# Half copies of b_stack, batch 1's first products by output chunk, and two evictions ahead of a scaling in the last stage

**Trace summary.** How to read it: one execution, slowest core, us unless ns; L and a number is a source line. 1 busy time by engine, 2 the same in 40 slices (tenths; PEclk the granted TensorE clock), 3 DMA queues, 4 the chain that set the end, 5 groups by cost and what they waited for, 6 DMA issues and landing times.

```text
span 296.8 us, 3377 instructions
## 1 busy us (share of the span) xinstructions
PE 280.6 (95%) x1320; PEld 192.2 (65%) x1320; DVE 201.7 (68%) x197; ACT 137.7 (46%) x129; POOL 24.3 (8%) x32
## 2 busy tenths in 40 slices
PE   7999999999999999999999999999998999999960
PEld 3667454368888888888888888888884344444420
DVE  3872023298789497596197197286936999999990
ACT  3243020255326328326325435435004999999760
POOL 1180000000000000000000000000000045323000
PEclk9999999999999999999999999999999999999996
DMA  6999999994498000997940000002964039999997
GB/s 235 397 423 418 413 409 399 388 439 169 183 433 375 0 1 0 339 449 267 360 144 0 0 0 0 0 0 59 401 250 141 1 57 264 277 304 300 318 423 320
DMA packets 11627, 69.42 MB, mean 234 GB/s; under 512 B 1392, under 2 KB 1392, under 8 KB 6656
## 3 DMA queue, kind: packets, MB, share of 16 engines
q1 hardware_dynamic: 9728, 59.79, 52.0%
q0 software_dynamic: 1296, 9.44, 12.4%
q10 hardware_dynamic: 592, 0.04, 0.1%
HBM read 52.49 MB, written 26.21 MB: 265 GB/s over the span
## 4 chain that ended last, share of the span: by engine, by line
PE 78%; DMA 8%; ACT 5%; DVE 5%; issue 2%; SPq 1%; DVEq 0%; ACTq 0%
PE ps L1141 48%; PE ps L1189 13%; PE ps L1025 6%; DMA y<-in_w 5%; PE ps L1035 3%; PE ps L1005 3%; DMA y<-in_x 3%; PE ps L1111 2%; ACT y L534 2%; PE ps L1057 1%; DVE resid_last L886 1%; DVE resid_four L886 1%; ACT scaled L569 1%; DVE part_lo L620 1%; ACT scaled L572 1%
## 5 line engine op out<-in xcount | busy, mean ns | idle before, releaser
L1141 PE MATMUL ps<-part_hi,layer_hi 128*128 128x512 f32 x208 | 81.1, 390 | 0.0
L1141 PE MATMUL ps<-part_lo,layer_hi 128*128 128x512 f32 x208 | 81.0, 389 | 0.0
L1141 PE MATMUL ps<-part_hi,layer_lo 128*128 128x512 f32 x208 | 80.9, 389 | 0.0
L1189 PE MATMUL ps<-y_q,w_q 128*128 128x512 bf16 x248 | 54.6, 379 | 1.1 <-ACT scaled L540 0.6
L728 DVE TENSOR_REDUCE tile_max<-y (+1 forms) x28 | 33.7, 1214 | 28.1 <-ACT y L472 28.1
L1141 PEld LDWEIGHTS ps<-part_hi,layer_hi 128*128 128x128 f32 x208 | 39.1, 188 | 8.3 <-issue 0.3
L1141 PEld LDWEIGHTS ps<-part_hi,layer_lo 128*128 128x128 f32 x208 | 39.0, 188 | 8.2
L1189 PEld LDWEIGHTS ps<-y_q,w_q 128*128 128x128 bf16 x248 | 23.5, 98 | 32.2 <-issue 3.2
L1141 PEld LDWEIGHTS ps<-part_lo,layer_hi 128*128 128x128 f32 x208 | 39.1, 188 | 7.8
L462 ACT ACTIVATE part_hi<-y 128x2048 fp32r (+1 forms) x13 | 24.8, 1911 | 25.5 <-PE ps L1141 22.1
L620 DVE TENSOR_TENSOR part_lo<-y,part_hi 128x2048 fp32r<-128x2048 f32 x15 | 34.3, 2288 | 2.6 <-ACT part_hi L425 1.6
(11 more groups left out here) (146 smaller groups left out, 264.0 us busy)
## 6 DMA issues: line engine op xcount, KB each, us to landing
y<-in_x SPq DMA_DIRECT2D x6, 2048.0 KB, 11.9
y<-in_w SPq DMA_DIRECT2D x2, 4096.0 KB, 25.7
out<-y POOLq DMA_DIRECT2D x8, 1024.0 KB, 10.2
y<-in_w SPq DMA_DIRECT2D x3, 2048.0 KB, 33.8
y<-in_w SPq DMA_DIRECT2D x4, 1024.0 KB, 11.6
y<-in_x SPq DMA_DIRECT2D x3, 1024.0 KB, 14.3
out<-in_x SPq DMA_DIRECT2D x3, 1024.0 KB, 24.1
resid_four<-in_x SPq DMA_DIRECT2D x1, 2048.0 KB, 9.5
```

Source lines behind the costliest of these rows:

```text
L1141: last = pe.matmul(ps[:, first_bank + c, :], w_part, x_part[h][:, k, :], start=(k == 0 and w_part is w_hi and x_part is part_hi), stop=(k ...
L1189: last = pe.matmul(ps[:, BANKS[j] + h, :], w_q[:, k, P * j:P * (j + 1)], y_q[par][:, k, N * h:N * (h + 1)], start=(k == 0), stop=(k == KC ...
```

**Starting point.**

| | before |
|---|---|
| median of 3 runs | 298.74 us |
| profiled execution | 298.52 us, span 296.8 us |
| TensorE (PE) busy | 280.6 us, 95% |
| VectorE (DVE) busy | 201.7 us, 68% |
| ScalarE (ACT) busy | 137.7 us, 46% |
| TensorE's share of the chain that ended last | 78% |

**Computes.**

```
# x: (8, 1024, 512) f32, cond: (8, 512); RANK = 8
ae    = layernorm(cond) * g + b
h     = gelu(ae @ w1 + b1)
xw    = h @ w2 + b2                        # (8, 2*512*8)
x_a, x_b = split(xw, 2)                    # each (8, 512, 8)
layer = base[None] + einsum('bdr,bkr->bdk', x_a, x_b)
y     = x + einsum('btc,bco->bto', x, layer)
# feed-forward part in fp8 (e4m3), one scale for all of y, one for the weight
y_q, w_q = quant_fp8(y), quant_fp8(weight) # scale = 448 / max|.|
out   = x + bf16((y_q @ w_q.T) * unscale + bias)
```

**Change tried.** Three edits. Stack 0's copies into b_stack are made in two halves of columns, on ScalarE with batch 1's x copy between them; other PSUM banks receive the spread factors, TensorE's order of the spreads is mixed with one piece of u_half, and the waits in front of the correction follow. Batch 1's first pass goes output chunk by output chunk (by_chunk), ScalarE copies the second part of x ahead of its second split, and VectorE does split_u(1) earlier. In the last stage's first tile TensorE finishes output chunks 0 and 1 ahead of 2 and 3, and ScalarE evicts them ahead of scale_y(2, 0).

```diff
--- before.py
+++ after.py
@@ -13,6 +13,7 @@
 SIDES = 2
 SLICES = SIDES * RANK
 QUAD = 32
+LEFT, RIGHT = slice(0, N // 2), slice(N // 2, N)
 COLS = P // QUAD
 GROUPS = RANK // COLS
 PIECES = ((0, 0, KC), (1, 0, KC), (2, 0, 2), (2, 2, 2), (3, 0, 2), (3, 2, 1), (3, 3, 1))
@@ -130,7 +131,7 @@
         H_BANK = 5
         ps_h_t = ps[:, 4, 0:KC * B].rearrange("p (k b) -> p k b", k=KC)
         PRODUCT_BANK = 6
-        HI_BANK, LO_BANK = ((4, 5), (4, 2)), ((0, 1), (5, 3))
+        HI_BANK, LO_BANK = ((4, 5), (2, 7)), ((0, 1), (1, 3))
         TURN_BANK = 4
         U_BANK = (0, 6)
         ps_maxima = ps[:, 4, 0:P]
@@ -445,9 +446,9 @@
                 act.wait_ge(u_mm, h + 1)
                 act.activation(u_hi[h], ps[:, U_BANK[h], :], ACT.Copy).then_inc(u_hi_ready, 1)
 
-            def keep_b(s):
+            def keep_b(s, cols=slice(0, N)):
                 act.wait_ge(factor_hi_mm, STACKS + s + 1)
-                act.activation(b_stack[0:2 * QUAD, s, :], ps[0:2 * QUAD, HI_BANK[1][s], :], ACT.Copy)\
+                act.activation(b_stack[0:2 * QUAD, s, cols], ps[0:2 * QUAD, HI_BANK[1][s], cols], ACT.Copy)\
                     .then_inc(stack_hi, 1)
 
             def split_x(b, h, par):
@@ -500,21 +501,22 @@
             act.activation(a_turned, ps[:, TURN_BANK, :], ACT.Copy).then_inc(turned, 1)
             keep_u(0)
             keep_product(1)
-            for s in range(STACKS):
-                keep_b(s)
+            keep_b(0, LEFT)
 
             act.wait_ge(x_in[1], 16)
             act.wait_ge(y_mm, 2)
             act.wait_ge(u_mm, 1)
             keep_x_part(1, 0, first_k_hi[1])
+            keep_b(0, RIGHT)
+            keep_b(1)
             keep_u(1)
 
             act.wait_ge(first_summed, 1)
             act.wait_ge(y_mm, 3)
             act.activation(layer_hi[:, :, 0:P], layer_sum[0][:, :, 0:P], ACT.Copy).then_inc(first_hi_ready, 1)
+            keep_x_part(1, 1, x_hi)
             act.wait_ge(layer_summed, 1)
             act.activation(layer_hi[:, :, P:2 * P], layer_sum[0][:, :, P:2 * P], ACT.Copy).then_inc(layer_hi_ready, 1)
-            keep_x_part(1, 1, x_hi)
             split_layer(1, 1)
             batch(1, 1)
             batch(2, 0)
@@ -547,9 +549,9 @@
                                ACT.Identity, bias=bias_col[:, j:j + 1], scale=unscale).then_inc(ffn_ready, 1)
 
             def second(t):
-                if t == 0:
-                    scale_y(2, 0)
                 for j in range(KC):
+                    if t == 0 and j == 2:
+                        scale_y(2, 0)
                     if t == LAST and j == KC - 1:
                         for h in range(HALVES):
                             finish_half(t, j, h)
@@ -670,9 +672,10 @@
                 dve.tensor_tensor(u_lo[h], ps[:, U_BANK[h], :], u_hi[h].bitcast(f32), ALU.subtract)\
                     .then_inc(u_lo_ready, 1)
 
-            def keep_b(s):
+            def keep_b(s, cols=slice(0, N)):
                 dve.wait_ge(factor_lo_mm, STACKS + s + 1)
-                dve.tensor_copy(b_stack[2 * QUAD:P, s, :], ps[2 * QUAD:P, LO_BANK[1][s], :]).then_inc(stack_lo, 1)
+                dve.tensor_copy(b_stack[2 * QUAD:P, s, cols], ps[2 * QUAD:P, LO_BANK[1][s], cols])\
+                    .then_inc(stack_lo, 1)
 
             def own_rows(b):
 
@@ -800,10 +804,10 @@
                 cols = slice(P * m, P * (m + 1))
                 dve.tensor_tensor(layer_sum[0][:, :, cols], sum_banks(4)[:, :, cols],
                                   base_sb[:, :, cols], ALU.add).then_inc(summed, 1)
+            split_u(1)
             dve.wait_ge(first_k_hi[1], 1)
             dve.tensor_tensor(part_lo[0][:, 0:2, :], y[:, 1, 0:2, 0:N], part_hi[0][:, 0:2, :].bitcast(f32),
                               ALU.subtract)
-            split_u(1)
             dve.wait_ge(x_hi, 3)
             dve.tensor_tensor(part_lo[0][:, 2:4, :], y[:, 1, 2:4, 0:N], part_hi[0][:, 2:4, :].bitcast(f32),
                               ALU.subtract).then_inc(x_lo, 1)
@@ -979,11 +983,11 @@
                                      start=True, stop=True)
                 last.then_inc(h_turned, 1)
 
-            def spread(side, parts, ready, banks, signal):
+            def spread(side, parts, ready, banks, signal, stacks=range(STACKS)):
 
                 pe.wait_ge(spread_ready, 1)
                 pe.wait_ge(ready, side + 1)
-                for s in range(STACKS):
+                for s in stacks:
                     pe.matmul(ps[:, banks[side][s], :], spread_rows[:, P * s:P * (s + 1)],
                               parts[side], start=True, stop=True).then_inc(signal, 1)
 
@@ -1007,24 +1011,24 @@
                                          start=False, stop=(group % GROUPS == GROUPS - 1 and k == KC - 1))
                 last.then_inc(w2_used, 1)
 
-            def by_passes(h, chunks, first_bank, waits, before_second=None):
+            def by_passes(h, chunks, first_bank, waits, before_second=None, by_chunk=False):
 
                 for n, (w_part, x_part) in enumerate(((layer_hi, part_hi), (layer_hi, part_lo),
                                                       (layer_lo, part_hi))):
                     if n == 1 and before_second:
                         pe.wait_ge(u_lo_ready, 2)
                         before_second()
-                    for k in range(KC):
-                        for ready, count in waits[n] if k == 0 else ():
+                    for ready, count in waits[n]:
+                        pe.wait_ge(ready, count)
+                    for k, c in ((k, c) for k in range(KC) for c in chunks) if n or not by_chunk else \
+                            ((k, c) for c in chunks for k in range(KC)):
+                        if n == 0 and k == 2 and c == chunks[0]:
+                            pe.wait_ge(x_hi, 2 * (first_bank // 4) + 1)
+                        for ready, count in waits[3].get((n, k, c), ()):
                             pe.wait_ge(ready, count)
-                        if n == 0 and k == 2:
-                            pe.wait_ge(x_hi, 2 * (first_bank // 4) + 1)
-                        for c in chunks:
-                            for ready, count in waits[3].get((n, k, c), ()):
-                                pe.wait_ge(ready, count)
-                            last = pe.matmul(ps[:, first_bank + c, :], w_part[:, k, P * c:P * (c + 1)],
-                                             x_part[h][:, k, :], start=(n == 0 and k == 0),
-                                             stop=(n == 2 and k == KC - 1))
+                        last = pe.matmul(ps[:, first_bank + c, :], w_part[:, k, P * c:P * (c + 1)],
+                                         x_part[h][:, k, :], start=(n == 0 and k == 0),
+                                         stop=(n == 2 and k == KC - 1))
                 return last
 
             def x_base(c):
@@ -1052,6 +1056,11 @@
                     if h == 1:
 
                         pe.wait_ge(corr_added, g + 1)
+                    else:
+
+                        pe.wait_ge(stack_lo, 2 + g)
+                        if g == 1:
+                            pe.wait_ge(stack_hi, 2 + STACKS)
                     for c in (2 * g, 2 * g + 1):
                         for u_part in (u_hi, u_lo):
                             last = pe.matmul(ps[:, c, :], b_stack[:, 0, P * c:P * (c + 1)], u_part[h],
@@ -1098,9 +1107,11 @@
             w2_product(5)
             u_half(1, (0, 1, 2))
             w2_product(6)
+            spread(1, product_hi, product_hi_ready, HI_BANK, factor_hi_mm, (0,))
             u_half(1, (3,))
-            spread(1, product_hi, product_hi_ready, HI_BANK, factor_hi_mm)
-            spread(1, product_lo, product_lo_ready, LO_BANK, factor_lo_mm)
+            spread(1, product_lo, product_lo_ready, LO_BANK, factor_lo_mm, (0,))
+            spread(1, product_hi, product_hi_ready, HI_BANK, factor_hi_mm, (1,))
+            spread(1, product_lo, product_lo_ready, LO_BANK, factor_lo_mm, (1,))
 
             def layer_half(b, first_bank, g):
                 stack = b_stack[:, b // PER_STACK, :] if isinstance(b, int) else \
@@ -1156,14 +1167,12 @@
             pe.wait_ge(stack_lo, 1)
             pe.wait_ge(own_ready, 2)
             layer_half(1, 4, 0)
-            pe.wait_ge(stack_hi, 1 + STACKS)
-            pe.wait_ge(stack_lo, STACKS)
             correct(0)
             pe.wait_ge(first_k_hi[1], 1)
             by_passes(0, (0, 1), 4, (((first_hi_ready, 1), (layer_summed, 1)), ((x_lo, 3),), ((first_lo_ready, 1),),
                                      {(0, 0, 1): ((layer_hi_ready, 3),),
                                       (2, 0, 1): ((layer_lo_ready, 3),)}),
-                      before_second=lambda: layer_half(1, 4, 1)).then_inc(y_mm, 1)
+                      before_second=lambda: layer_half(1, 4, 1), by_chunk=True).then_inc(y_mm, 1)
             by_passes(0, (2, 3), 4, (((layer_hi_ready, 4),), (), ((layer_lo_ready, 4),), {})).then_inc(y_mm, 1)
             correct(1)
```

(15 more changed lines are left out.)

**After the run.** New time over old: 0.9971, so close to no change.

The changed kernel took 297.72 us (median of 7 runs, 297.58 to 298.54), the kernel before 298.77 us beside it: a ratio of 0.9971, 95% interval 0.9961 to 0.9981. On a second chip the same kernel took 298.06 us against 298.74 us, ratio 0.9979 (0.9970 to 0.9989). So by the ratios the change is worth 0.6 to 0.9 us. The prediction had 298.5 us, its range began at 298.05 us, and it gave "faster by over 0.2%" a chance of 0.16.

A forecast was written before the change was run, and what follows sets the result against it. It took a chain through b_stack's copies to hold TensorE in batch 1's layer stage and VectorE to bound the last stage. 298.74 us less 0.2 us, with nothing from the last stage, gave 298.5 us, range 298.05 to 298.85 us.

The forecast's parts named there:

- The layer stage: Batch 1's layer stage: half copies start layer product and sums some 0.3 us earlier; VectorE's low part caps the gain at 0.2 us.
- exchanging the x copy and the split: Batch 1's layer stage, ScalarE: moves nothing, since four products remain behind ScalarE's last piece either way.
- The moved scaling and TensorE: Last stage: scaling ends near 238.8 us, ahead of its rounding; TensorE starts tile 1 0.7 us earlier, waits that out.
- The last stage is worth nothing: Last stage: tile 2 waits for VectorE, busy 14.58 of 15 us with its chain unchanged, so the edits gain nothing.
- The slower side: Last stage: late output chunk 1 holds the moved scaling until 240.6 us, rounding 1.2 us late: 299.7 us; slower, chance 0.07.

**Why the prediction was wrong.**

**What decided.** The prediction gave the layer stage 0.2 us and the last stage nothing; by the ratios the change brought 0.63 to 0.87 us. The kernel before was bounded in its last stage by the DMA queues, not by VectorE: with VectorE alone delayed by 0.37 us it took 298.43 us against 298.68 us, no longer, and with the last stage's edits alone, which leave VectorE's chain 0.14 us longer, it took 0.57 us less. The change got 0.27 us in batch 1's layer stage and left the queues less to move at the end: 70 us after the start of the last maximum 0.21 to 0.24 MB were left, before 0.34 MB. At the 422 GB/s that the stores reach near the end this is an estimated 0.2 to 0.3 us; for the last stage's edits alone (0.12 MB left) the same estimate gives 0.5 us. VectorE's last instruction ends 0.36 us later from the last maximum (65.92 us against 65.56 us), and yet the end follows 5.9 to 6.2 us behind it, before 6.8 us. VectorE's chain is then close to the bound (1.30 us more of it cost 1.0 us), and the two parts' gains seem not to add up: from the layer stage's edits alone the kernel got 0.66 us, from the last stage's alone 0.57 us, from both 0.63 to 0.87 us, each by some 0.3 us either way, so that this isn't shown beyond the noise.

**The layer stage: right in its worth.** The prediction took the first half copy of b_stack to bring layer product, sums and splits forward and to give 0.2 us, and said that exchanging the x copy and the split moves nothing. The sums started 0.20 us earlier, where 0.3 us was expected; the exchange was not tried by itself. From the last w2 product to the last maximum the time fell from 167.81 us to 167.53 us, and in every trace with these edits it was 167.49 to 167.56 us; with the last stage's edits alone it was 167.80 us.

**The moved scaling and TensorE: right.** The scaling was expected to end near 238.8 us, ahead of the rounding that needs it; it ended at 238.93 us. TensorE was expected to start tile 1 about 0.7 us earlier and to wait that out ahead of tile 2: it started 0.70 us earlier and waited 0.76 us for VectorE.

**The last stage is worth nothing: wrong, and this is the step that failed.** It was read from VectorE's busy share, 14.58 of 15 us, that VectorE's chain sets the end; that chain was also taken as unchanged, and became 0.36 us longer. The same row had a DMA share of 1.05, and the last store took 5.6 us to land. Both were full, and a delay of VectorE by 0.37 us, which made the kernel no slower, showed that VectorE did not hold the end. What the prediction did not follow is what the earlier evictions release: the first accumulating transfer (1 MB added to the output by DMA, issued by GpSimd), 1.9 us earlier, at a time when the DMA engines were idle before (share 0.00 from 236 to 240 us). In the changed kernel that transfer is free: leaving it out altogether gave 298.06 us, the same as with it. Held by 6.3 us, until the second one is due as well, it cost 2.9 us (301.00 us). Held by 2.8 us it cost nothing measurable (ratio 0.9974 against 0.9971 and 0.9979), with 0.26 MB left at 70 us. So in the whole change the early launch is not needed. Alone on the kernel before, the last stage's edits brought 0.57 us; their trace has the early launch and also shorter third and fourth issues by GpSimd (0.86 and 0.85 us), and no run tells these two apart.

**A term that was missing.** The layer stage's edits alone gave 0.66 us (interval 0.36 to 0.99 us by the ratio), the layer stage itself 0.27 us. Their trace shows a VectorE chain 0.37 us later in the last stage, and GpSimd's third and fourth issue of an accumulating transfer at 1.10 and 0.86 us in place of 1.88 and 1.85 us. The kernel before with VectorE alone delayed shows the same (1.09 and 0.86 us) and the same 0.08 MB less left at 70 us (0.26 against 0.34 MB), an estimated 0.2 us at 422 GB/s. With the 0.27 us that makes some 0.5 us, within the interval. Before, both issues overlap a VectorE instruction and end just behind it. The Trainium skill, page "SBUF — State Buffer", section "SBUF: two separate sides", says that a DMA issued from GpSimd cannot write its descriptors while VectorE runs in a mode that holds the shared port pair. This case's traces agree in their times: the two issues ended 0.09 and 0.08 us behind VectorE's, and a later one of 1.79 us, which both kernels have, ended 0.07 to 0.08 us behind a rounding pass that it overlapped. That it is this lock was not isolated by a run of its own, and the gain of 0.25 us in the run with VectorE alone delayed is not set apart from nothing by its interval.

**The slower side.** It was a moved scaling that holds VectorE's rounding up. It didn't happen; the rounding waited for VectorE's own scaling (0.20 us) in both kernels.

**What stays open.** That TensorE's earlier tile 1 brings some of the gain has no run of its own; its lead was seen to be waited out. Why VectorE has a gap of 0.28 us ahead of tile 1's rounding in kernels with the layer stage's edits, whose VectorE program is one instruction longer, isn't explained. How the 0.6 to 0.9 us split beyond the 0.27 us of the layer stage lies within the intervals of some 0.3 us.

**What to carry to other kernels.**

Where a compute engine and the DMA queues are both full in a stretch, a busy share doesn't say which one sets the end (here 14.58 of 15 us for VectorE and a DMA share of 1.05): delay the engine by a few tenths of a microsecond, and look at how long the last store takes to land and what the queues have left. For every eviction that is moved, follow what it releases; here a transfer of 1 MB that started while the queues were idle was free, and the same transfer 6.3 us later cost 2.9 us. A gain that takes one bound away ends at the next one: here two parts measured at about 0.6 us each gave 0.63 to 0.87 us together.

**What the runs showed that was not expected.**

- A VectorE chain that is later by 0.37 us shortened two GpSimd issues from 3.73 to 1.95 us together, and the kernel before was no slower for it.
- The stretch with accumulating transfers and some plain stores moved 304 to 307 GB/s with the DMA engines always busy (share 1.03 to 1.04, 252 to 284 us), the plain stores at the end (284 to 292 us) 405 to 422 GB/s.
- Holding one transfer is far from linear: 2.8 us of delay cost nothing that can be measured, 6.3 us cost 2.9 us.
- One more VectorE instruction of 0.59 us moved VectorE's chain by only 0.23 us, since an idle gap of 0.28 us ahead of it was gone.
